# One-hot tiles by comparing the iota with one number per partition, in three edge passes of a graph network

## What was changed

Each comparison of a [128, 4, n] tile, which took the iota and the digits as two tensors with repeated elements, becomes four comparisons of the [128, n] iota, each with one bfloat16 number per partition. The signal goes out with the last of them. Pass 4's comparison, which has its iota in PSUM, stays as it was.

```diff
@@ softmax_pass, make_pick (pass 1)
-                    nc.vector.tensor_tensor(pick_b[:, s, :].rearrange("p (g n) -> p g n", g=G),
-                                            c["iota_bf"].unsqueeze(1).broadcast_to([P, G, P]),
-                                            bcast(local[:, bass.ds(u * G, G)], [P, G, P]), ALU.is_equal).then_inc(pick_b_done, 1)
+                    for g in range(G):
+                        ins = nc.vector.tensor_scalar(pick_b[:, s, g * P:(g + 1) * P], c["iota_bf"], local[:, bass.ds(u * G + g, 1)],
+                                                      None, ALU.is_equal)
+                    ins.then_inc(pick_b_done, 1)
@@ softmax_pass, count (pass 2)
                     for hot, digits, n in ((lo_hot, src_lo, P), (hi_hot, src_hi, NT)):
-                        ins = nc.vector.tensor_tensor(hot[:, s % 2], c["iota_bf"][:, 0:n].unsqueeze(1).broadcast_to([P, G, n]),
-                                                      bcast(digits[:, bass.ds(u * G, G)], [P, G, n]), ALU.is_equal)
+                        for g in range(G):
+                            ins = nc.vector.tensor_scalar(hot[:, s % 2, g], c["iota_bf"][:, 0:n], digits[:, bass.ds(u * G + g, 1)], None,
+                                                          ALU.is_equal)
                     ins.then_inc(hot_done, 1)
@@ conv_pass, make_pick (pass 3)
-                    nc.vector.tensor_tensor(pick[:, k % deep].rearrange("p (g n) -> p g n", g=G),
-                                            c["iota_bf"].unsqueeze(1).broadcast_to([P, G, P]),
-                                            bcast(local[:, bass.ds(u * G, G)], [P, G, P]), ALU.is_equal).then_inc(pick_done, 1)
+                    for g in range(G):
+                        ins = nc.vector.tensor_scalar(pick[:, k % deep, g * P:(g + 1) * P], c["iota_bf"], local[:, bass.ds(u * G + g, 1)],
+                                                      None, ALU.is_equal)
+                    ins.then_inc(pick_done, 1)
```

## The program it belongs to

```python
h = relu(layernorm(x)); x = x + typed_attention(h, src, dst, edge_type, node_type)   # pass 1: dot, softmax per dst
h = relu(layernorm(x)); x = x + gat(h, src, dst)                                      # pass 2: a_src[src] + a_dst[dst], softmax
h = relu(layernorm(x)); x = x + graph_conv(h, src, dst)                               # pass 3: segment_sum(h[src], dst), degrees
h = relu(layernorm(x)); x = x + clipped_attention(h, src, dst)                        # pass 4: dot, exp(clip(score))

def graph_conv(feat, src, dst, weight, bias):
    out_deg = clip(segment_sum(ones, src), 1.0); in_deg = clip(segment_sum(ones, dst), 1.0)
    h = feat * out_deg[:, None] ** -0.5
    agg = segment_sum(h[src], dst)
    return relu((agg @ weight) * in_deg[:, None] ** -0.5 + bias)
```

## The kernel as it stood

| what | value |
|---|---|
| kernel, median of 3 runs | 9041.6 us (9041.57 to 9041.85) |
| the profiled execution | 9051.07 us, span 9049.3 us |
| busy: TensorE, VectorE, ScalarE, GpSimd | 6261.3, 5160.1, 2510.1, 6197.7 us |
| gathers of passes 1 to 4, first to last start | 429.3 to 2435.3, 2622.2 to 4633.2, 4837.3 to 6805.1, 6968.8 to 8929.6 us |
| median of one gather, passes 1 to 4 | 946, 944, 944, 946 ns |
| mean of one gather, passes 3 and 4 | 954, 947 ns |
| VectorE busy in 500 us of passes 1 to 4 | 394.89, 335.99, 101.23, 329.86 us |
| L761, pass 1's comparison (x440) | 303.9 us, 691 ns each; idle before it that the rows ended: 208.5 us |
| L901, pass 2's two comparisons (x440 each) | 302.9 us, 689 ns each; 159.1 us, 362 ns each |
| L1037, pass 3's comparison (x440) | 302.0 us, 688 ns each |

### One profiled run, no edit

How to read it: one execution, slowest core, us unless ns; L and a number is a source line. 1 busy time by engine, 2 the same in 40 slices (tenths; PEclk the granted TensorE clock), 3 DMA queues, 4 the chain that set the end, 5 groups by cost and what they waited for, 6 DMA issues and landing times. The chain is left out here.

```text
span 9049.3 us, 157405 instructions
## 1 busy us (share of the span) xinstructions
PE 6261.3 (69%) x38682; PEld 5052.5 (56%) x38683; DVE 5160.1 (57%) x13794; ACT 2510.1 (28%) x6808; POOL 6197.7 (68%) x6387
## 2 busy tenths in 40 slices
PE   3878777878768888888864444444447777777777
PEld 3766666666536666666654333333334565656564
DVE  5377777777766666666663122222213666666666
ACT  1434444444354444444443000000002111111111
POOL 1277777777637777777764777777772777777773
PEclk9977887777765555555556555555555777887878
DMA  3433333333312222222212222222221333333332
GB/s 122 195 105 104 104 105 105 105 105 104 97 42 55 55 55 55 55 55 55 55 44 50 53 52 53 53 53 53 53 53 58 106 106 106 106 106 106 107 106 67
DMA packets 378893, 729.21 MB, mean 81 GB/s; under 512 B 169498, under 2 KB 218961, under 8 KB 372374
## 3 DMA queue, kind: packets, MB, share of 16 engines
q0 software_dynamic: 250464, 619.90, 26.0%
q1 hardware_dynamic: 100810, 97.55, 3.3%
q10 hardware_dynamic: 27500, 10.39, 0.5%
HBM read 650.51 MB, written 76.88 MB: 80 GB/s over the span
## 5 line engine op out<-in xcount | busy, mean ns | idle before, releaser
L458 POOL DMA_INDIRECT edges_rows<-kv_typed,edges_idx_r x1563 | 1528.4, 978 | 516.0 <-issue 470.0
L458 POOL DMA_INDIRECT edges_rows<-gat_rows,edges_idx_r x1563 | 1534.8, 982 | 486.7 <-issue 419.8
L458 POOL DMA_INDIRECT edges_rows<-conv_rows,edges_idx_r x1563 | 1490.4, 954 | 540.9 <-issue 464.3
L458 POOL DMA_INDIRECT edges_rows<-kv_rows,edges_idx_r x1563 | 1479.5, 947 | 510.1 <-issue 409.8
L1026 PE MATMUL edges_ps_sum<-edges_rows,edges_pick 128*128 x3520 | 875.6, 430 | 1117.9 <-POOLq L465 1059.2
L618 PE MATMUL edges_ps_sum<-edges_wv,edges_pick 128*128 128x132 f32 x7040 | 1596.8, 396 | 8.0 <-DVE sums L816 6.1
L618 PEld LDWEIGHTS edges_ps_sum<-edges_wv,edges_pick 128*128 128x128 f32 x7040 | 1363.7, 285 | 222.9 <-issue 211.1
L1026 PEld LDWEIGHTS edges_ps_sum<-edges_rows,edges_pick 128*128 128x128 f32 x3520 | 764.6, 322 | 1228.8 <-issue 1228.8
L1046 DVE TENSOR_TENSOR sums<-sums,edges_ps_sum 128x129 f32 x440 | 127.5, 290 | 1565.7 <-PE edges_ps_sum L1026 1565.7
L1123 PE MATMUL edges_ps_q<-q,edges_pick_t 128*128 x3520 | 656.0, 344 | 502.8 <-DVE edges_prod L1186 501.6
L1123 PEld LDWEIGHTS edges_ps_q<-q,edges_pick_t 128*128 128x128 f32 x3520 | 563.1, 243 | 595.4 <-issue 595.1
(11 more groups left out here) (342 smaller groups left out, 10488.7 us busy)
## 6 DMA issues: line engine op xcount, KB each, us to landing
kv_typed<-l0pre_out SPq DMA_DIRECT2D x49, 1024.0 KB
edges_rows<-kv_typed,edges_idx_r POOLq DMA_INDIRECT x1563
edges_rows<-gat_rows,edges_idx_r POOLq DMA_INDIRECT x1563
edges_rows<-conv_rows,edges_idx_r POOLq DMA_INDIRECT x1563
edges_rows<-kv_rows,edges_idx_r POOLq DMA_INDIRECT x1563
edges_feat_r<-visit_features ACTq DMA_DIRECT2D x660, 10.0 KB
kv_rows<-l3pre_kv SPq DMA_DIRECT2D x7, 896.0 KB, 4.1
edges_flag_r<-visit_flags ACTq DMA_DIRECT2D x220, 16.0 KB
```

The lines of the kernel that those rows point to most:

```text
L458: pool.indirect_dma_start(rows[:, k, g * width:(g + 1) * width], None, table, bass.IndirectOffsetOnAxis(ap=idx_r[:, k, g:g + 1], axis=0)). ...
```

## Forecast, written ahead of the run

The prediction took GpSimd's gathers to bound all four edge passes. About 20 us off in each of passes 1 and 2 and 10 in pass 3, 45 to 50 with some given back, led to 9000 us, range 8930 to 9130.

## On the chip

The kernel now needs 0.65% more time.

The kernel takes 9100.6 us (9097.5 to 9101.7), against 9041.6 us before on the same chip: a ratio of 1.0065, 95% interval 1.0048 to 1.0082, so it is slower by 59 us.

What follows compares the result with a forecast made beforehand.

Steps and rivals of the forecast that it cites:

- GpSimd bounds every pass, and VectorE counts only by the gathers that it holds: All four edge passes: gathers set a floor of about 1,950 us per pass; VectorE matters only through GpSimd's excess.
- the way to slower: Pass 2: eight operations take 1.6 us instead of 0.9, VectorE becomes the bound, about 9150 us; chance of slower 0.32.
- The short comparisons let gathers pass: Passes 1 to 3: comparisons with a number do not hold gathers, read from one lasting 0.94 us against 1.39.
- The old comparisons cause a third to half of the gathers' time over the floor: Passes 1 to 3: two-tensor comparisons cause that share of an excess of about 50, 59 and 16 us per gather.
- Pass 1 gives 20 us: Pass 1: gathers no longer held by the comparison of two tensors take about 20 us off.
- pass 1 hides up to 0.2 us more per visit in its wait for rows: Pass 1: VectorE's no change or 0.2 us more per visit disappears in its wait, 208.5 us over 440 visits.

## Afterwards

### Why the prediction was wrong

**The outcome's main cause.** The kernel is 59 us slower because VectorE became the bound of pass 2. VectorE's pace is its time per visit without its waits for gathered rows. The eight short comparisons and their addresses raised it from 4.29 to 4.70 us, past the 4.50 us in which GpSimd gathers the rows of a visit. The trace shows it twice: the gathers of pass 2 stretch over 40 us more, with GpSimd waiting for a free ring slot up to 3.4 us at a time, and VectorE ends so late that the next pass's gathers start 23 us later. With pass 2's comparisons put back alone the loss is gone (9036.1 us, not to be told from before), and with the four of 49 columns left out and nothing put in their place the kernel runs 41 us under before.

**GpSimd bounds every pass, and VectorE counts only by the gathers that it holds: this step failed in pass 2.** It held before the change (GpSimd's pace 4.55 us, VectorE's 4.29) and not after it (4.50 and 4.70). The prediction itself named VectorE's small reserve there, 0.29 us of waiting per visit, as the way to slower, but took it for the less likely case. For that case it put the eight comparisons at up to 0.7 us more per visit and the kernel at about 9150 us; its own 0.4 us beyond the reserve over 440 visits are 176 us, which give about 9220, less whatever gathers gain. Measured are 0.41 us more: 0.30 with addresses that are fixed in the program, and 0.11 for addresses from registers. The 0.30 use up the reserve (4.55 less 4.29): with fixed addresses the kernel was still 18 us slower than before. So the 0.11 come on top, and they are the other 41 of the 59 us. The prediction had no term for this register work beside the price of an operation.

**The short comparisons let gathers pass: right.** It was read from a gather of 0.94 us with a `tensor_scalar` inside it, and that row does not show it: the `tensor_scalar` began 0.74 us after the gather, and at the gather's start stood four small additions of two tensors (L788), which did not hold it either. In pass 2 before the change 85 gathers started beside such additions, and none took more than 0.96 us. The traces show it otherwise. For every gather of a stretch the time over 0.945 us was put to the VectorE instruction that was running when it started, from the timelines. In pass 2 after the change, 405 gathers started inside short comparisons and lost 2.3 us together; before, 251 started inside the two comparisons of tensors and lost 14 of the 52 us held in that stretch. In pass 3, where no other instruction of VectorE's loop has two inputs in SBUF (the on-chip memory), the mean gather fell from 954 to 945 ns and the pass by 13.5 us, where 10 were forecast; changed alone it gives 15.6 us.

**The old comparisons cause a third to half of the gathers' time over the floor: in no pass.** They caused a quarter in pass 2 (14 of 52 us), three quarters in pass 1 (39 of 53) and nearly all of it in pass 3. That the gathers of pass 2 still got shorter by 24 us, where 20 were forecast, is in part luck: the weighting, which the change left alone, came to hold 22 us in the stretch instead of 38.

The Trainium skill's page "SBUF — State Buffer", section "Who interferes with whom", says that a Vector instruction with two SBUF inputs contends with a GpSimd instruction that reads SBUF. The traces agree for the long ones: with the comparison of 4 x 49 columns made on two tensors again in pass 2, a gather with it at its start took 1.24 us instead of 0.94. The same section says that a `tensor_scalar` in a two-port mode contends with GpSimd too. No row shows whether these comparisons ran in such a mode; GpSimd did not pay for them, while VectorE's instructions did get longer: the comparisons of pass 2 that began 0.4 to 0.7 us after a gather's start lasted 0.36 us by the median, the others 0.25. It cost little pace, as the eight still took 1.22 us to the next instruction's start by the median and at most 1.27 in 19 of 20 visits.

**Pass 1 gives 20 us: the failed step in that pass.** The comparison did cause most of the held time there, 39 of 53 us between 500 and 2400 us. But when it let go, the weighting (the product of the gathered rows and their weights) took its place, from under 1 us to 38 of 56. The four short comparisons end about 0.07 us later than the one (0.68 us from first start to the next instruction's, 0.61 before), and at the new time the weighting, which has two SBUF inputs as well, lies over a gather's start. Timeline of pass 1, before and after:

```profile
1525.70 0.69 DVE L761 TENSOR_TENSOR x<-iota_bf,edges_local 128x512 bf16<-128x512 bf16 x1 [0.23 <-issue]
1526.03 1.18 POOL L458 DMA_INDIRECT edges_rows<-kv_typed,edges_idx_r  x1 [0.30 <-issue]
```

```profile
1533.77 0.68 DVE L802 TENSOR_TENSOR edges_wv<-edges_rows,edges_wv 128x512 f32<-128x512 f32 x1
1533.86 1.41 POOL L458 DMA_INDIRECT edges_rows<-kv_typed,edges_idx_r  x1 [0.30 <-issue]
```

That pass 1 hides up to 0.2 us more per visit in its wait for rows was right: the wait fell from 208.5 to 118.4 us, 0.2 us per visit, and the pass grew by 6, most of it in the gathers.

**What stays open.** Why the weighting and not another instruction came to lie on the gathers' starts was not tried. The places depend on all of VectorE's order, as two runs showed that shifted it unasked: with the four comparisons of 49 columns made one of two tensors again the gathers of pass 2 took 1010 ns in the mean, and with one sum more ahead of the old comparisons 1020, against 982 before.

### What to carry to other kernels

Work out each engine's own pace per round, its waits for the others taken off, and hold the change against the smallest gap between them: here a reserve of 0.26 us per visit decided, and register work for addresses draws on it as well as instructions. Splitting one instruction into four pays for four fixed costs; it is worth it where the engine idles (pass 3: 101 of 500 us busy) and not where it is nearly the bound. Where two engines hold each other, removing one instruction that holds does not remove the hold if another of the same kind comes to stand in its place.

### What the runs showed of the hardware

- In pass 2 a comparison with a number per partition costs almost the same for 49 columns (median 236 ns) as for 128 (250 ns), and such instructions start about 0.15 us apart; with bfloat16 in and float32 out, in pass 3, the median is 282 ns. The Trainium skill's page "VectorE: DVE Perf Modes", section "The TRN2 errata", states a fixed extra latency per instruction; the two medians agree with that.
- An address from a register costs sequencer operations of 40 and 57 ns. The eight comparisons of a visit take 1.22 us with such addresses and with fixed ones, and VectorE's pace is still 0.11 us longer with them; most of that shows as idle time ahead of a later instruction.
- The place of a long two-input instruction against a gather's start decides. The weighting and the old comparisons held the gathers that began inside them; the 42 gathers of pass 2 before the change that began up to 0.1 us ahead of the weighting or the comparison of 512 elements took 0.96 us at most. With the 49 columns by one comparison behind four short ones it was otherwise: a comparison that began 0.06 us after the gather still held it by 0.30 us, nearly its own length (0.35 us). What makes that case different stays open.
